# Last steps of a two-layer attention kernel reordered, with gathers that accumulate onto x1 in SBUF

### What is the reference?

```python
h = jnp.maximum(_layernorm(x, axis=-1), 0.0)
x = x + _L0_gnn_ref(h, adj, adj, Wq, bq, Wk, bk, Wv, bv)
h = jnp.maximum(_layernorm(x, axis=-1), 0.0)
x = x + _L1_gnn_ref(h, adj, weight, linear_i, linear_j)

# _L0: q = h @ Wq + bq; k = h @ Wk + bk; value = h @ Wv + bv
#      softmax(q @ k.T / sqrt(512) + adj + adj) @ value
# _L1: wh = (h @ weight).reshape(n, 8, 64)
#      e = leaky_relu(awh_i[:, None] + awh_j[None]) + (1.0 - adj) * -1e10
#      softmax(e, axis=1) applied to wh, head by head
```

### Which lines change?

Five PSUM banks instead of four take the one-hot products, and the last value product has a bank of its own. In the last step with scores, the value products trail the scores by four blocks instead of two. x1 is read back from DRAM in pieces of two tiles; x1 of the last two tiles is copied in SBUF by ScalarE. For the last two tiles the normalised rows are transposed by TensorE into PSUM, and not by a DMA transpose. The gathers add their rows onto x1 in SBUF (an indirect DMA with an add), so VectorE makes one sum a tile. The reduction over partitions on GpSimd is moved behind its step. In all steps, adding adj to the scores and taking the maximum become one VectorE instruction, and the per-row term r is added to the maximum instead of to the scores.

```diff
-SPLIT = 7
-PRE = 12
+LAST_LAG = 4
+SPLIT = 8
+SEEDS = 5
...
+LOWEST = -3.0e38
...
-        qk_ps, av_ps, wh_ps = bank[0:4], bank[4], bank[6]
+        qk_ps, wh_ps = bank[0:4], bank[6]
...
-        idxt_ps, fix_ps = bank[5], bank[0:4]
+        idxt_ps, fix_ps, turn_ps = bank[6], bank[0:SEEDS], bank[7]
...
+        def av_of(t):
+            return bank[5] if isinstance(t, int) and t == NT - 1 else bank[4]
+        def turned(tl):
+            return isinstance(tl.t, int) and tl.t >= NT - 2
+        def gathered(t):
+            return (gath_in[t // Q], 16 * Q) if t < 24 else (gath_in[6 + (t - 24) // 2], 32)
+        def read_back(t):
+            return x1_in[t // Q], 32 if t // Q < NG - 1 else 16
+        def tile_of(a):
...
-            def load_x1(n, tiles):
-                sp.dma_start(x1_all[:, n * Q:n * Q + tiles],
-                             out_rows[n * Q:n * Q + tiles].rearrange("t p n -> p t n")).then_inc(x1_in[n], 16)
+            def load_x1(n):
+                sp.dma_start(x1_all[:, 2 * n:2 * n + 2],
+                             out_rows[2 * n:2 * n + 2].rearrange("t p n -> p t n")).then_inc(x1_in[n // 2], 16)
...
                 for g in range(NB):
-                    if ta is not None:
-                        transpose(ta, g)
-                    if load_back and g >= 1:
+                    if load_back and g >= LAST_LAG:
                         sp.wait_ge(qk_done, NB * tq.t + g)
-                        load_x1(g - 1, Q)
+                        for n in range(2 * (g - LAST_LAG), 2 * (g - LAST_LAG) + 2):
+                            load_x1(n)
+                    if ta is not None:
+                        transpose(ta, g)
...
             def last_product(ta, tl):
+                sp.wait_ge(qk_done, NB * NT)
...
-                    if g == 0:
-                        sp.wait_ge(qk_done, NB * NT)
-                        sp.wait_ge(x1_out, 16 * (NT - 2))
-                        load_x1(NG - 1, Q - 2)
-                    if g == 1:
-                        send_x1(tl)
-                    if g == 3:
-                        transpose_h1(tl)
-                    if g == 4:
+                    if g < NB - 1:
+                        if g == NB - 2:
+                            sp.wait_ge(x1_out, 16 * (NT - 2))
+                        load_x1(2 * LAST_LAG + g)
+                    if g == 2:
...
                         sp.dma_start(idx_dram, idx16[:, :]).then_inc(idx16_out, 16)
-                sp.wait_ge(x1_out, 16 * (NT - 1))
-                sp.dma_start(x1_all[:, NT - 2], out_rows[NT - 2]).then_inc(x1_in[NG - 1], 16)
-                sp.wait_ge(idx16_out, 16)
-                sp.dma_start(idx_row, idx_dram.rearrange("t p -> (t p)").partition_broadcast(P)).then_inc(idx_row_in, 16)
+                    if g == 3:
+                        send_x1(tl)
+                        sp.wait_ge(p_lo, NB * (NT - 1))
+                        sp.wait_ge(idx16_out, 16)
+                        sp.dma_start(idx_row, idx_dram.rearrange("t p -> (t p)").partition_broadcast(P))\
+                            .then_inc(idx_row_in, 16)
...
-                transpose_h1(tl)
...
             with sp.Else():
-                for n in range(NT // 2):
+                for n in range(NT // 2 - 1):
                     sp.wait_ge(sum_ok, 2 * (n + 1))
-                    sp.dma_start(out_rows[2 * n:2 * n + 2].rearrange("t p n -> p t n"), gath[:, 2 * n:2 * n + 2])\
+                    sp.dma_start(out_rows[2 * n:2 * n + 2].rearrange("t p n -> p t n"), x1_all[:, 2 * n:2 * n + 2])\
                         .then_inc(out_out, 16)
-                sp.wait_ge(out_out, 16 * (NT // 2))
+                for t in range(NT - 2, NT):
+                    sp.wait_ge(sum_ok, t + 1)
+                    sp.dma_start(out_rows[t], x1_all[:, t]).then_inc(out_out, 16)
+                sp.wait_ge(out_out, 16 * (NT // 2 + 1))
...
                 for t in range(t0, t1):
-                    if t % Q == 0:
-                        pool.wait_ge(av_done, NB * (NT - 1) + t // Q + 1)
-                    pool.indirect_dma_start(out=gath[:, t], out_offset=None, in_=wh_dram[:, :],
-                                            in_offset=bass.IndirectOffsetOnAxis(idx_all[:, t:t + 1], 0))\
-                        .then_inc(gath_in[t // Q], 16)
+                    if t < NT - 2:
+                        pool.wait_ge(*read_back(t))
+                    else:
+                        pool.wait_ge(x1_kept, t - (NT - 2) + 1)
+                    pool.indirect_dma_start(out=x1_all[:, t], out_offset=None, in_=wh_dram[:, :],
+                                            in_offset=bass.IndirectOffsetOnAxis(idx_all[:, t:t + 1], 0),
+                                            compute_op=ALU.add)\
+                        .then_inc(gathered(t)[0], 16)
...
             def first_gathers():
+                reduce_over_rows()
                 pool.wait_ge(idx_ok, 1)
...
-            main_phase(pool, step, (step_n,), (2,), before=reduce_over_rows, between=first_gathers)
+            main_phase(pool, step, (step_n,), (2,), between=first_gathers)
...
+            def turn_high(tl):
+                act.wait_ge(turn_mm, tl.t - (NT - 2) + 1)
+                act.wait_ge(wh_mm, tl.t)
+                nc.scalar.activation(tile_of(h1t[:, 0]), turn_ps[:, :], ACT.Relu).then_inc(h1_hi, 1)
...
+            def wh_evict(tl):
+                act.wait_ge(wh_mm, tl.t + 1)
+                if isinstance(tl.t, int) and tl.t == NT - 1:
+                    act.wait_ge(h1t_in, 16 * (NT - 2))
+                    nc.scalar.activation(late[:, 0], wh_ps[:, :], ACT.Copy, scale=LATE_UP / W_UP).then_inc(late_hi, 1)
+                act.wait_ge(wh_out, 16 * tl.t)
+                nc.scalar.activation(whs[:, :], wh_ps[:, :], ACT.Copy, scale=1.0 / W_UP).then_inc(wh_ok, 1)
...
-                    if tl is not None and g == 2:
-                        act.wait_ge(h1_ok, tl.t + 1)
-                        act.wait_ge(h1t_in, 16 * tl.t)
-                        nc.scalar.activation(h1s[:, 0], xt[:, tl.par], ACT.Relu).then_inc(h1_hi, 1)
-                    if tl is not None and g == (5 if tq is not None or ta is not None else NB - 1):
-                        act.wait_ge(wh_mm, tl.t + 1)
-                        if ta is None:
-                            act.wait_ge(h1t_in, 16 * NT)
-                            nc.scalar.activation(late[:, 0], wh_ps[:, :], ACT.Copy, scale=LATE_UP / W_UP)\
-                                .then_inc(late_hi, 1)
-                        act.wait_ge(wh_out, 16 * tl.t)
-                        nc.scalar.activation(whs[:, :], wh_ps[:, :], ACT.Copy, scale=1.0 / W_UP).then_inc(wh_ok, 1)
+                    if tl is not None and not turned(tl):
+                        if g == 2:
+                            h1_high(tl)
+                        if g == 5:
+                            wh_evict(tl)
+                if tl is not None and turned(tl):
+                    act.wait_ge(x1_ok, tl.t + 1)
+                    act.wait_ge(qk_done, NB * NT)
+                    nc.scalar.activation(x1_all[:, tl.t], x1[:, :], ACT.Copy).then_inc(x1_kept, 1)
+                    turn_high(tl)
+                    wh_evict(tl)
...
+            def idx_out():
+                dve.wait_ge(idxt_mm, 1)
+                nc.vector.tensor_scalar(idx16[:, :], idxt_ps[0:NT, 0:P], float((NT - 1) * P), None,
+                                        op0=ALU.subtract).then_inc(idx16_ok, 1)
...
             def step(tq, ta, tl):
-                ahead = 2 if tq is None and ta is not None else 0
+                last = tq is None
+                ahead = 5 if last and ta is not None else 0
                 for g in range(ahead):
                     p_low(ta, g)
+                if last and ta is not None:
+                    idx_out()
...
                     dve.wait_ge(x1_out, 16 * tl.t)
-                    nc.vector.scalar_tensor_tensor(x1[:, :], av_ps[:, :], rinv[:, 0:1], xt[:, tl.par],
+                    if ta is None:
+                        dve.wait_ge(x1_kept, 1)
+                    nc.vector.scalar_tensor_tensor(x1[:, :], av_of(tl.t)[:, :], rinv[:, 0:1], xt[:, tl.par],
                                                    ALU.mult, ALU.add).then_inc(x1_ok, 1)
...
-                    if ta is not None and tq is None and g == 3:
-                        dve.wait_ge(idxt_mm, 1)
-                        nc.vector.tensor_scalar(idx16[:, :], idxt_ps[0:NT, 0:P], float((NT - 1) * P), None,
-                                                op0=ALU.subtract).then_inc(idx16_ok, 1)
...
                         dve.wait_ge(qk_done, NB * tq.t + g + 1)
-                        nc.vector.scalar_tensor_tensor(s, qk_ps[g % 4][:, :], r_all[:, ds(tq.t, 1)], s,
-                                                       ALU.add, ALU.add).then_inc(s_done, 1)
-                        dve.wait_ge(s_done, NB * tq.t + g + 1)
-                        link(nc.vector.reduce_max(bmax[:, g:g + 1], s, AX.X))
```

(179 more changed lines are left out.)

### What does the profiler show before the change?

How to read it: one execution, slowest core, us unless ns; L and a number is a source line. 1 busy time by engine, 2 the same in 40 slices (tenths; PEclk the granted TensorE clock), 3 DMA queues, 4 the chain that set the end, 5 groups by cost and what they waited for, 6 DMA issues and landing times.

```text
span 1690.0 us, 24283 instructions
## 1 busy us (share of the span) xinstructions
PE 1632.6 (97%) x7433; PEld 732.6 (43%) x7433; DVE 1203.9 (71%) x2507; ACT 424.9 (25%) x942; POOL 170.8 (10%) x189
## 2 busy tenths in 40 slices
PE   7899999999999999999999999999999999999865
PEld 3344444444444444444444444444444444444321
DVE  6888597767777777777777777777777767776537
ACT  3133222222222222222222222222222222222110
POOL 2333300000000000000000000000000000000043
PEclk9999999999999999999999999999999999999977
DMA  7455355555555555555555555555555555554878
GB/s 238 123 161 131 124 150 124 122 119 122 125 126 122 119 123 127 122 130 130 130 130 130 125 123 124 128 120 125 130 130 122 123 119 121 122 127 111 249 187 306
DMA packets 416275, 233.27 MB, mean 138 GB/s; under 512 B 345968, under 2 KB 345968, under 8 KB 416112
## 3 DMA queue, kind: packets, MB, share of 16 engines
q1 hardware_dynamic: 413680, 224.47, 54.8%
q0 software_dynamic: 2560, 8.39, 1.6%
HBM read 115.35 MB, written 33.56 MB: 88 GB/s over the span
## 4 chain that ended last, share of the span: by engine, by line
PE 86%; DVE 7%; POOL 2%; issue 2%; DMA 2%; ACT 0%; SPq 0%; DVEq 0%; POOLq 0%; ACTq 0%
PE bank L1030 86%; POOL v L535 2%; DVE h1t L712 1%; DVE stats L689 1%; DVE rows L700 1%; DVE rows L705 1%; DMA v<-in_L_gnn_Wk_dram 0%; DVE ci L871 0%; DVE cm L868 0%; DVE rows L873 0%; DMA v<-wh_scratch,idx_all 0%; DMA h1t<-h1s 0%; POOL rstd L491 0%; DMA work<-gmat 0%; DVE wijf L762 0%
## 5 line engine op out<-in xcount | busy, mean ns | idle before, releaser
L1030 PE MATMUL bank<-v,work 128*128 128x512 f16 x3072 | 698.3, 381 | 7.0 <-DMA work<-gmat 6.1
L1030 PE MATMUL bank<-ht,tb 128*128 128x512 f16 x3072 | 693.4, 379 | 0.0
L1030 PEld LDWEIGHTS bank<-v,work 128*128 128x128 f16 x3072 | 301.2, 98 | 373.2 <-DMA work<-gmat 8.9
L1030 PEld LDWEIGHTS bank<-ht,tb 128*128 128x128 f16 x3072 | 300.6, 98 | 362.5
L873 DVE SCALAR_TENSOR_TENSOR rows<-bank,r_all,rows 128x512 f32<-128x512 f32 x256 | 189.0, 738 | 204.0 <-PE bank L1030 204.0
L611 ACT ACTIVATE rows<-rows,shift 128x512 f32<-128x512 f32 x256 | 181.5, 709 | 415.2 <-DVE shift L881 415.2
L829 DVE SCALAR_TENSOR_TENSOR gmat<-rows,gmat 128x512 f16<-128x512 f32 x256 | 174.2, 681 | 11.8 <-ACT gmat L627 11.8
L876 DVE TENSOR_REDUCE bmax<-rows 128x1 f32<-128x512 f32 x256 | 175.6, 686 | 8.9
L868 DVE MAX8 cm<-rows 128x8 f32<-128x512 f32 x256 | 175.6, 686 | 0.2 <-DVE r_all L824 0.2
L871 DVE FIND_INDEX8 ci<-cm,rows 128x8 uint32<-128x512 f32 x256 | 175.2, 684 | 0.0
L627 ACT ACTIVATE gmat<-rows 128x512 f16<-128x512 f32 x256 | 154.7, 616 | 11.9 <-DMA work<-gmat 8.7
(11 more groups left out here) (92 smaller groups left out, 674.6 us busy)
## 6 DMA issues: line engine op xcount, KB each, us to landing
rows<-in_adj_dram SPq DMA_DIRECT2D x256, 256.0 KB, 3.1
rows<-in_x_dram SPq DMA_DIRECT2D x8, 1024.0 KB, 6.4
tt_scratch<-rows SPq DMA_DIRECT2D x8, 1024.0 KB, 5.2
tb<-tt_scratch SPq DMA_DIRECT2D x32, 256.0 KB, 2.7
xt<-in_x_dram SPq DMA_DIRECT2D x32, 256.0 KB, 3.1
out_dram<-x SPq DMA_DIRECT2D x32, 256.0 KB, 3.3
out_dram<-v SPq DMA_DIRECT2D x16, 512.0 KB, 4.1
wh_scratch<-whs SPq DMA_DIRECT2D x31, 256.0 KB, 3.4
```

The source lines that it names most:

```text
L1030: ins = nc.tensor.matmul(dst, a, b, start=first and n == 0 and m == 0, stop=last and n == len(cs) - 1 and m == 2)
```

### What were the times without the change?

| | |
|---|---|
| median of 3 runs | 1692.9 us (1688.9 to 1697.11) |
| the profiled execution's own time | 1691.82 us |
| its span | 1690.0 us |
| TensorE matmuls busy | 1632.6 us (97%) |
| VectorE busy | 1203.9 us (71%) |
| ScalarE busy | 424.9 us (25%) |
| GpSimd busy | 170.8 us (10%) |
| granted TensorE clock, last two slices of 40 | 7 tenths of full; 9 or more before them |
| DMA rate, last three slices | 249, 187, 306 GB/s (mean of the span 138) |

### What did the forecast say?

TensorE was taken to bound the kernel up to the last steps, then the DMA engines: from 1636 us, gathers about 20 us and stores 22 us gave a span near 1678. Predicted 1680 us, range 1667 to 1695.

### Faster or slower?

Run time went up by 0.55%.

| | before | after |
|---|---|---|
| median | 1693.06 us (4 runs, 1688.9 to 1697.11) | 1701.93 us (4 runs, 1701.22 to 1702.16) |
| ratio after / before | | 1.0055, 95% interval 1.0033 to 1.0078 |
| span of the profiled execution | 1690.0 us | 1699.4 us |
| VectorE busy | 1203.9 us | 1029.5 us |
| DMA queue 0 (the gathers) | 2560 packets, 8.39 MB | 4608 packets, 8.39 MB |

The kernel became about 9 us slower, where 13 us of gain were forecast. The two traces show a gain ahead of the gathers and a loss from them on.

What follows compares the result with a forecast made beforehand.

Steps and rivals of the forecast that it cites:

- The price of an accumulating gather: Gathers at the kernel's end: estimated 1.5 times the plain packet time of 0.87 us, because the destination is read too.
- the worst case: Kernel end: adding gather costs three times the plain one, in packets or GpSimd issue; about 1702 us; slower given 0.08.
- The sum of the forecast: Kernel end, from 1636 us: some 19 gathers about 20 us plus stores 22 us, a span near 1678 us.
- at the plain price: Kernel end, if an adding gather costs the same as a plain one: span forecast at 1670 us.
- at double: Kernel end, if an adding gather costs twice a plain one: span forecast at 1686 us.
- The moved reduction: Before the gathers: with the second-to-last row tile sooner, lets them start near 1614 us instead of 1624.74.
- The start of the one-hot products: One-hot sums near the end: forecast to start near 1636 us instead of 1649, those 13 us not all kept.
- Turning the rows on TensorE: Before the last layer-1 product: removes about 5 us of its 12.87 us wait for a chain ending in a DMA transpose.
- The last value product: Last product: four products held back until scores finish remove its waits for transposed blocks and slow matmuls, some 7 us.
- The fused VectorE pass: Scores, up to the last steps: saves one 0.69 us pass a block, but only in slack, so counted as nothing.
- VectorE left the end of the path: Kernel end: one of VectorE's two passes a tile goes, about 20 us of work; then DMA engines bound the end.
- The way to the other side: Kernel end: adding gather costs three times the plain one and the last sums wait; near 1702 us; slower given 0.08.

### Why was the prediction wrong?

The forecast was 1680 us, 13 us faster; the kernel became 9 us slower, 1701.9 us against 1693.1. The main cause is the accumulating gather. With the add taken out of the gathers, and nothing else touched, the kernel took 1682.5 us, 19.5 us less. Second comes the partition reduction on GpSimd that was moved behind its step: with it alone back in its place the kernel took 1693.6 us, 8.4 us less. Both undone gave 1673.1 us. So there are 20.3 us of gain (with the addition of x1 left out in that run), 20.5 us of loss by the add and 8.4 us of loss by the reduction. These are differences of neighbouring runs and come to 8.5 us against the kernel before as it ran beside them (1693.4 us).

- **The price of an accumulating gather was mis-sized; this is the step that turned the sign.** The prediction took 1.5 times the packet time of a plain gather and left its issue on GpSimd at 1.25 us. Measured: 1.61 us of sixteen DMA engines against 0.87 (51.6 us over 32 gathers against 27.7, 1.86 times), 144 packets against 80 (4608 and 2560 over 32 gathers), and one gather each 1.84 us against 1.25. The issue was named only in the worst case, but it set the pace of the whole end: 24 gathers behind the last rsqrt take 44 us and not 30. With the reduction in its old place, the add alone made the issue of the last gather 18.1 us later (1671.40 us against 1653.30). Where stores and gathers overlap, the full DMA engines moved 272 GB/s with adding gathers and 377 GB/s with plain ones.
- **The sum of the forecast was also too small by itself.** It took 20 us for 19 gathers at 1.5 times 0.87 us; they make 24.8 us. With that the span would have been forecast near 1683 us and not 1678, at the plain price near 1675 and not 1670, at double near 1691 and not 1686. The measured span is 1699.4 us, so this slip is not what turned the sign.
- **The moved reduction was counted as a help, and it cost 8.4 us.** The prediction said that it, with the second-to-last row tile going through sooner, lets the gathers start near 1614 us. They did start at 1613.0 us, but they did so as well (1612.6 us) with the reduction back in its old place, so the reduction had no part in it. Behind the reduction and ahead of the next ordinary operation GpSimd stands idle for 7.2 to 8.2 us in every kernel, opened by a MODIFY_POOL_CONFIG. The trace of the kernel before shows it, 7.31 us behind the reduction. The move put it between the eighth gather and the rsqrt that the last layer-1 product waits for. The Trainium skill, GPSIMD Engine Reference, section 2.1 Instruction dispatch, says that the first call to freshly loaded GpSimd code pays a load of about 6 us with no visible instruction. The idle times here show no instruction either and are somewhat longer; that they are such a load is not shown.
- **The start of the one-hot products was forecast at 1636 us and came at 1650.75.** Besides the idle time above, eight gathers of 1.84 us stood in GpSimd's queue ahead of the rsqrt: its statistics were there at 1618 us, it ran at 1635.4. In the kernel before the statistics came at 1632.65 us, while the sixth of the seven gathers ahead of the rsqrt was issued, and it ran at 1634.24; the queue cost 1.6 us there and the prediction missed it. Turning the rows on TensorE brought 3.6 us where 5 were forecast (4.1 us from that rsqrt to the layer-1 product, 7.7 before). A last part stays open: TensorE starts the one-hot products 4.0 us after their last operand is written, where before it was 0.1 us. The other kernels in the new order have 1.8 to 2.8 us there, with plain gathers too, and the old order with adding gathers has 0.1 us. So it came with the new order, and no run shows by which of its parts. With the add taken out and the reduction in its old place the one-hot products started at 1636.5 us: without the two costs the new order did what was forecast.
- **The last value product ended sooner, as forecast, and by more.** Some 7 us were expected; it ended at 1616.0 us and not at 1629.1, 13.1 us sooner. Some 3.8 us of that were there long before, at 400 us (next point). Its waits for transposed blocks are gone.
- **The fused VectorE pass was counted as nothing, and some 2 us of gain stand beside it.** In the steady steps it indeed gave nothing (TensorE busy 100.00 of 100.00 us in both). But in the second step, where the pipeline fills, TensorE waited 2.15 us for the first transposed block in the kernel before, and just as long in the old order with adding gathers; in the five kernels with the fused pass there is no wait. In the kernel before the next twelve matmuls then took 4.42 us, at a granted clock of 0.77 to 0.80; in the old order with adding gathers they took 2.76 us at 1.00 after the same wait, so that part does not belong to the pass. Near 400 us the same VectorE instruction (x1 of a tile) starts at 406.0 us in the kernel before, at 404.7 in the old order with adding gathers, and at 402.0 to 403.1 in the five. No run undid the fused pass alone.
- **VectorE left the end of the path, as forecast, but what it saved was not what the end waited for.** In the old order, adding gathers took 31 VectorE passes away and the kernel still became slower, 1705.7 us against 1693.4.
- **The way to the other side was named, and its time (1702) is near the measured one by luck.** It took three times the plain price; measured were 1.86 times in packet time and 1.47 times in issue, and the one-hot products started 14.75 us later than it assumed. The chance given to a slower kernel, 8%, was too small for an operation of which the trace had no row.

The first wait of the second step on TensorE, in the kernel before and in the old order with adding gathers:

```profile
238.20 4.42 PE L1030 MATMUL bank<-v,work 128*128 128x512 f16 x12 [2.15 <-DMA work<-gmat]
```

```profile
238.56 2.76 PE L1029 MATMUL bank<-v,work 128*128 128x512 f16 x12 [2.15 <-DMA work<-gmat]
```

### What carries over to other kernels?

Moving an addition into a DMA is not free because the compute engine no longer does it: cost it on the engine that issues it and in the DMA engines, and compare with what the relieved engine gives back. Here one 0.69 us pass a tile on VectorE was traded for 0.59 us more of GpSimd issue and 0.74 us more of all sixteen DMA engines, and in the old order, where VectorE worked to the very end, that trade cost 12.3 us. Whether the new order with plain gathers and the addition on VectorE is the fastest form was not run. When an operation of GpSimd is moved, look for a MODIFY_POOL_CONFIG and the idle time behind it, and keep the way back off the path. In a queue of issues, put the short instruction on which other engines wait ahead of the long run.

### What did the runs show of the hardware?

- An indirect gather of 128 rows of 2 KB that adds onto SBUF: 1544 ns of issue on GpSimd (946 plain), 6.3 us to landing (4.3 plain), 144 packets (80 plain), for the same counted bytes.
- Adding gathers, issued one each 1.85 us with no stores beside them, hold 92.8% of sixteen DMA engines while they move 139 GB/s.
- The way back from the partition reduction to ordinary GpSimd operations: 7.2 to 8.2 us idle in all seven kernels, with no instruction shown in it. It moves with the reduction, and gathers issued between the two do not set it off.
- The adding gather is bound to GpSimd's own queue: the Trainium skill, DMA: Bandwidth & Descriptors, section SWDGE vs HWDGE vs iDMA, gives accumulation to the software queue only, and in these traces the adding gathers, like the plain ones, are in the queue named software_dynamic.
